# The start of a two-layer transformer kernel in another order: masks last, q and k weights first, one constant early, element 1 in between

**Profile.** The page is one execution under the profiler, slowest core; times in us unless marked ns, Lnnn a source line. Parts: engine busy times, 40 slices in busy tenths (PEclk is TensorE's granted clock), DMA queues, the critical chain, the costliest instruction groups (busy, mean ns, idle before and its releaser), DMA issues.

```text
span 881.0 us, 17680 instructions
## 1 busy us (share of the span) xinstructions
PE 719.4 (82%) x7091; PEld 282.1 (32%) x7097; DVE 697.1 (79%) x1207; ACT 578.9 (66%) x1123; POOL 143.6 (16%) x298
## 2 busy tenths in 40 slices
PE   4764899999999986768767999999999999985464
PEld 4431443334333433433422222222222222323353
DVE  7568877977797557498679999999999999784556
ACT  1132577677767675667733899899999898894141
POOL 5223000000000115243133000000000000013403
PEclk9975899999999999798966999999999999998587
DMA  9392010111010000000443010101001000000001
GB/s 281 105 267 85 3 40 17 26 39 40 13 29 3 4 2 1 0 1 1 169 88 140 3 38 3 39 4 38 22 20 39 2 3 4 3 1 1 1 1 48
DMA packets 25550, 35.68 MB, mean 41 GB/s; under 512 B 5705, under 2 KB 12580, under 8 KB 25124
## 3 DMA queue, kind: packets, MB, share of 16 engines
q1 hardware_dynamic: 25468, 34.55, 14.3%
HBM read 20.52 MB, written 14.02 MB: 39 GB/s over the span
## 4 chain that ended last, share of the span: by engine, by line
PE 45%; DVE 32%; ACT 9%; POOL 6%; issue 4%; DMA 2%; SPq 1%; POOLq 0%; ACTq 0%; another core or an unknown queue 0%; DVEq 0%
PE ps L1411 15%; DVE nmax L1063 12%; DVE nmax_far L1063 10%; PE ps L1383 10%; PE ps L1358 6%; ACT probs L807 4%; PE ps L1328 2%; PE ps L1435 1%; POOL rstd L554 1%; ACT OS L796 1%; PE ps L1392 1%; DVE bn L960 1%; DMA OS<-masks_in 1%; PE ps L1484 1%; PE ps L1525 1%
## 5 line engine op out<-in xcount | busy, mean ns | idle before, releaser
L807 ACT ACTIVATE probs<-ps 128x512 f32<-128x512 f32 (+1 forms) x832 | 437.9, 579 | 129.7 <-PE ps L1383 66.9
L1063 DVE TENSOR_REDUCE nmax<-ps 128x2 f32<-128x1024 f32 (+3 forms) x256 | 283.3, 1118 | 33.8 <-PE ps L1364 22.0
L1411 PE MATMUL ps<-probs,Vx 128*9 128x256 f32 x3328 | 249.9, 376 | 8.9 <-ACT OS L796 7.6
L1063 DVE TENSOR_REDUCE nmax_far<-ps 128x2 f32<-128x1024 f32 (+2 forms) x192 | 207.9, 1083 | 8.0 <-PE ps L1358 6.8
L1358 PE MATMUL ps<-TK,TQ 48*128 48x512 bf16 (+3 forms) x896 | 168.0, 379 | 35.8 <-DVE nmax L1063 18.1
L1383 PE MATMUL ps<-TQ,TK 51*128 51x512 bf16 (+3 forms) x896 | 161.1, 368 | 7.8 <-ACT probs L807 3.8
L1383 PEld LDWEIGHTS ps<-TQ,TK 51*128 51x128 bf16 x896 | 41.3, 93 | 167.4 <-ACT probs L807 149.2
L1411 PEld LDWEIGHTS ps<-probs,Vx 128*9 128x9 f32 x3328 | 51.7, 89 | 126.5 <-issue 63.3
L603 POOL TENSOR_TENSOR nmax<-nmax,zeros 128x16 bf16<-128x16 f32 x32 | 7.0, 220 | 480.2 <-DVE nmax L1069 412.5
L1358 PEld LDWEIGHTS ps<-TK,TQ 48*128 48x128 bf16 x896 | 44.8, 96 | 83.1 <-DVE nmax L1063 42.2
L1364 PE MATMUL ps<-half_bf 64*128 64x128 bf16 x512 | 37.3, 230 | 0.0
(11 more groups left out here) (226 smaller groups left out, 787.9 us busy)
## 6 DMA issues: line engine op xcount, KB each, us to landing
stack<-arena SPq DMA_DIRECT2D x8, 768.0 KB, 3.9
TQ<-stack SPq DMA_DIRECT2D x32, 192.0 KB, 3.6
TK<-stack SPq DMA_DIRECT2D x32, 192.0 KB, 4.4
stack<-arena SPq DMA_DIRECT2D x8, 512.0 KB, 4.0
stack<-arena SPq DMA_DIRECT2D x8, 256.0 KB, 2.6
arena<-down_in SPq DMA_DIRECT2D x1, 1536.0 KB, 6.5
X<-x_in SPq DMA_DIRECT2D x2, 512.0 KB, 5.3
TMP<-rope_in SPq DMA_DIRECT2D x1, 1024.0 KB, 9.4
```

The source lines that it names most:

```text
L807: act.activation(probs[:, s % 2, j, 0:width], ps[:, second_bank(L, n, s, j), 0:width], ACT.Exp, scale=SCALE).then_inc(exps, 1)
L1063: dve.tensor_reduce((nmax, nmax_far)[half][:, par, qt // 4, :, col], ps[:, at:at + 2, 0:plan.keys(jj)], AX.X, ALU.max, negate=True)\
L1411: ins = pe.matmul(ps[32 * j:32 * j + VW, VALUE_BANK, q0:q1], Vx[:, n, kt, j, :], probs[:, s % 2, j, off:off + q1 - q0], start=(first and p ...
```

**Starting point.**

| what | value |
|---|---|
| median of 3 runs | 883.0 us (879.91 to 884.33) |
| the profiled execution | 882.73 us, span 881.0 us |
| busy share PE, DVE, ACT, POOL | 82%, 79%, 66%, 16% |
| mean granted TensorE clock | 0.919 |
| PE busy, 0 to 13 us / 13 to 25 / 33 to 48 | 1.3 / 11.9 / 6.3 us |
| DVE busy, 62 to 75 us / 75 to 90 | 8.9 / 14.5 us |
| POOL busy, 62 to 75 us | 10.2 us |

**Task.**

```python
x = x + ln(attn0(ln(x)))            # x: (2, 1024, 128), 16 heads of 8
...
def attn0(x):                        # L = 64, DHE = 4
    q_lat = (x @ Wq_down).reshape(b, t, H, L)      # likewise k_lat, v_lat
    q_c = einsum('bthl,ld->bhtd', q_lat, Wq_up_c)  # likewise q_e, k_c, k_e, v
    q = concatenate([q_c, rope(q_e, cos, sin)], -1)
    k = concatenate([k_c, rope(k_e, cos, sin)], -1)
    att = softmax(where(causal, q @ k.T / sqrt(8), -inf))
    return (att @ v) @ Wc
```

**Modification.** SyncE loads the second element's x behind the down weights, and the masks behind the rope table. TensorE's transposes and ScalarE's first copy wait for the identity alone. The folds of q and k each signal by themselves; VectorE copies q's result, ScalarE k's. The fold of v comes behind the projections of element 0, in PSUM bank 0, and the transposes of element 1 come before the values. ScalarE takes the parts of element 0 in another order and copies element 1's transposed x before the last of them. GpSimd fills `TK` with ones as its second instruction, and splits the biases of the third branch behind the second maximum split of group 0 instead of before the first. SyncE places the first maximum before the last stores of element 1.

```diff
@@ block.sync
-            for b in range(B):
+            def load_x(b):
                 sp.dma_start(X[:, KT * b:KT * b + KT, :], ...).then_inc(sem(f"x_in{b}"), 16)
-            sp.dma_start(ident[:, :], a["ident"]).then_inc(sem("const_in"), 16)
+            load_x(0)
+            sp.dma_start(ident[:, :], a["ident"]).then_inc(sem("ident_in"), 16)
             for q, name in ((0, "upq"), (2, "upk"), (4, "upv")):
                 sp.dma_start(ups[:, q, :], a[name]).then_inc(sem("ups_in"), 16)
             sp.dma_start(down, a["down"]).then_inc(sem("down_in"), 16)
-            sp.dma_start(masks, a["masks"]).then_inc(sem("const_in"), 16)
+            load_x(1)
             sp.dma_start(rope, a["rope"]).then_inc(sem("rope_in"), 16)
+            sp.dma_start(masks, a["masks"]).then_inc(sem("masks_in"), 16)
...
+                restack(L, 1, range(2))
+                place_max(L, 0, 0)
+                restack(L, 1, range(2, 3))
                 if L == 0:
-                    restack(L, 1)
-                    place_max(L, 0, 0)
                     place_max(L, 0, 1)
-                else:
-                    restack(L, 1, range(2))
-                    place_max(L, 0, 0)
-                    restack(L, 1, range(2, 3))
@@ block.gpsimd
             pool.memset(neg_half[:, :], -0.5).then_inc(sem("pool_const"), 1)
+            pool.memset(TK[:, :, :, :], 1.0).then_inc(sem("pool_const"), 1)
             pool.wait_ge(sem("pool_const"), 1)
...
+                        if L == 0 and n == 0 and qh == 1:
+                            bias_parts()
...
-            constants = ((zeros[:, :], 0.0), (TK[:, :, :, :], 1.0), (Vx[:, :, :, :, :], 1.0),
+            constants = ((zeros[:, :], 0.0), (Vx[:, :, :, :, :], 1.0),
...
-            bias_parts()
             split_max(0)
@@ block.scalar
-            act.wait_ge(sem("const_in"), 32)
+            act.wait_ge(sem("ident_in"), 16)
             act.activation(ident_bf[:, :], ident[:, :], ACT.Copy).then_inc(sem("act_const"), 1)
-            act.activation(half_bf[:, :, :], masks, ACT.Copy).then_inc(sem("act_const"), 1)
...
             to_xnT("ln0", LN0_BANK, range(2))
+            act.wait_ge(sem("folded_ps"), 2)
+            act.activation(wqk[0][:, 1]..., bank(1)[:, 0:256]..., ACT.Copy).then_inc(sem("folded_k"), 1)
+            act.wait_ge(sem("masks_in"), 16)
+            act.activation(half_bf[:, :, :], masks, ACT.Copy).then_inc(sem("act_const"), 1)
             part(0, 0, 0)
+            part(0, 0, 1)
             part(0, 1, 0)
-            part(0, 0, 1)
+            to_xnT("ln0", LN0_BANK, range(2, CHUNKS))
             part(0, 1, 1)
             act.wait_ge(sem("v_ps0"), 1)
             for ins in values(0, 0, V_BANK[0][0]):
                 ins.then_inc(sem("v_done0"), 1)
-            to_xnT("ln0", LN0_BANK, range(2, CHUNKS))
@@ block.vector
             dve.wait_ge(sem("folded_ps"), 1)
-            for side in range(2):
-                dve.tensor_copy(wqk[0][:, side]..., bank(side)[:, 0:256]...).then_inc(sem("folded"), 1)
-            dve.tensor_copy(wv[0][:, :], bank(2)[:, 0:P]).then_inc(sem("folded"), 1)
+            dve.tensor_copy(wqk[0][:, 0]..., bank(0)[:, 0:256]...).then_inc(sem("folded"), 1)
             dve.wait_ge(sem("rope_in"), 16)
             rotate(0)
             rotate(1)
+            dve.wait_ge(sem("folded_ps"), 3)
+            dve.tensor_copy(wv[0][:, :], bank(0)[:, 0:P]).then_inc(sem("folded"), 1)
             last_part(0, 0)
@@ block.tensor
-            pe.wait_ge(sem("const_in"), 32)
+            pe.wait_ge(sem("ident_in"), 16)
             transpose_xn("ln0", LN0_BANK, range(2))
...
             for side in range(2):
                 for h in range(H // 2):
-                    pe.matmul(...)
+                    ins = pe.matmul(...)
+                ins.then_inc(sem("folded_ps"), 1)
+
+            pe.wait_ge(sem("xnT"), 2)
+            pe.wait_ge(sem("folded_k"), 1)
+            pe.wait_ge(sem("folded"), 1)
+            q_or_k(0, 0, QK_BANK[0][0]).then_inc(sem("qk_ps0"), 1)
+            q_or_k(0, 1, QK_BANK[0][1]).then_inc(sem("qk_ps0"), 1)
+
+            pe.wait_ge(sem("qk_full0"), 1)
             for h in range(H // 2):
-                ins = pe.matmul(ps[:, 2, 2 * DH * h:2 * DH * h + 2 * DH], down[:, 2, h, :], ups2[:, :, 4, :],
+                ins = pe.matmul(ps[:, 0, 2 * DH * h:2 * DH * h + 2 * DH], down[:, 2, h, :], ups2[:, :, 4, :],
                                 start=True, stop=True)
             ins.then_inc(sem("folded_ps"), 1)
-
-            pe.wait_ge(sem("folded"), 3)
-            pe.wait_ge(sem("xnT"), 2)
-            q_or_k(0, 0, QK_BANK[0][0]).then_inc(sem("qk_ps0"), 1)
-            q_or_k(0, 1, QK_BANK[0][1]).then_inc(sem("qk_ps0"), 1)
-
-            pe.wait_ge(sem("qk_full0"), 1)
+            transpose_xn("ln0", LN0_BANK, range(2, CHUNKS))
+
+            pe.wait_ge(sem("folded"), 2)
             values(0, 0, V_BANK[0][0]).then_inc(sem("v_ps0"), 1)
-            transpose_xn("ln0", LN0_BANK, range(2, CHUNKS))
```

More of the change, by code:

```diff
@@ L618, in _ @@
             inv_std("ln0", 3, 1)
-            constants = ((zeros[:, :], 0.0), (TK[:, :, :, :], 1.0), (Vx[:, :, :, :, :], 1.0),
+            constants = ((zeros[:, :], 0.0), (Vx[:, :, :, :, :], 1.0),
                          (bias3[:, :], 0.0), (ones3[:, :], 1.0), (ones_bf[:, :], 1.0), (nmax3_cols[:, :, :, :], 0.0))
-            assert len(constants) + 1 == POOL_CONSTS
+            assert len(constants) + 2 == POOL_CONSTS
             for dst, value in constants:
@@ L831, in _ @@
             to_xnT("ln0", LN0_BANK, range(2))
+            act.wait_ge(sem("folded_ps"), 2)
+            act.activation(wqk[0][:, 1].rearrange("p r (h d) -> p r h d", h=H),
+                           bank(1)[:, 0:256].rearrange("p (h r d) -> p r h d", h=H, r=2), ACT.Copy)\
+                .then_inc(sem("folded_k"), 1)
+            act.wait_ge(sem("masks_in"), 16)
+            act.activation(half_bf[:, :, :], masks, ACT.Copy).then_inc(sem("act_const"), 1)
             part(0, 0, 0)
+            part(0, 0, 1)
             part(0, 1, 0)
-            part(0, 0, 1)
+            to_xnT("ln0", LN0_BANK, range(2, CHUNKS))
             part(0, 1, 1)
@@ L1138, in _ @@
             dve.wait_ge(sem("folded_ps"), 1)
-            for side in range(2):
-                dve.tensor_copy(wqk[0][:, side].rearrange("p r (h d) -> p r h d", h=H),
-                                bank(side)[:, 0:256].rearrange("p (h r d) -> p r h d", h=H, r=2))\
-                    .then_inc(sem("folded"), 1)
-            dve.tensor_copy(wv[0][:, :], bank(2)[:, 0:P]).then_inc(sem("folded"), 1)
+            dve.tensor_copy(wqk[0][:, 0].rearrange("p r (h d) -> p r h d", h=H),
+                            bank(0)[:, 0:256].rearrange("p (h r d) -> p r h d", h=H, r=2))\
+                .then_inc(sem("folded"), 1)
             dve.wait_ge(sem("rope_in"), 16)
@@ L1524, in _ @@
                 for h in range(H // 2):
-                    pe.matmul(ps[:, side, 32 * h:32 * h + 32], down[:, side, h, :],
-                              ups2[:, :, 2 * side:2 * side + 2, :], start=True, stop=True)
-            for h in range(H // 2):
-                ins = pe.matmul(ps[:, 2, 2 * DH * h:2 * DH * h + 2 * DH], down[:, 2, h, :], ups2[:, :, 4, :],
-                                start=True, stop=True)
-            ins.then_inc(sem("folded_ps"), 1)
-            pe.wait_ge(sem("folded"), 3)
+                    ins = pe.matmul(ps[:, side, 32 * h:32 * h + 32], down[:, side, h, :],
+                                    ups2[:, :, 2 * side:2 * side + 2, :], start=True, stop=True)
+                ins.then_inc(sem("folded_ps"), 1)
             pe.wait_ge(sem("xnT"), 2)
+            pe.wait_ge(sem("folded_k"), 1)
+            pe.wait_ge(sem("folded"), 1)
             q_or_k(0, 0, QK_BANK[0][0]).then_inc(sem("qk_ps0"), 1)
@@ L1537, in _ @@
             pe.wait_ge(sem("qk_full0"), 1)
+            for h in range(H // 2):
+                ins = pe.matmul(ps[:, 0, 2 * DH * h:2 * DH * h + 2 * DH], down[:, 2, h, :], ups2[:, :, 4, :],
+                                start=True, stop=True)
+            ins.then_inc(sem("folded_ps"), 1)
+            transpose_xn("ln0", LN0_BANK, range(2, CHUNKS))
+            pe.wait_ge(sem("folded"), 2)
             values(0, 0, V_BANK[0][0]).then_inc(sem("v_ps0"), 1)
-            transpose_xn("ln0", LN0_BANK, range(2, CHUNKS))
             pe.wait_ge(sem("xnT"), CHUNKS)
```

**After the run.** The edit saved 1.3% of the run time.

The changed kernel took 870.39 us (median of 7 executions, 865.33 to 876.23) against 882.53 of the kernel before on the same chips: a ratio of 0.9874, 95% interval 0.9848 to 0.9899, so 12.1 us faster. In the profiled execution (873.32 us, slower than the median by 2.9) the span is 871.5 us against 881.0.

A forecast was written before the change was run, and what follows sets the result against it. Up to about 90 us the kernel was taken as a serial chain over all engines. 11 us at attention's first matmul plus 3 for the bias split made 14 off 883, so 869 us, 863 to 877 in 8 of 10 cases.

The forecast's parts named there:

- TensorE starts earlier and the fold of v leaves the stretch: Kernel start: masks no longer hold TensorE, q and k folds run from about 12 to 18.7, projections come 6.5 us earlier.
- The early fill of TK: Kernel start: the large constant, filled at the start, frees GpSimd and VectorE off the path; no term in the sum.
- Element 1 earlier: Projections of element 1: start near 37 us instead of 47.74, done 11 to 13 us earlier.
- the first step: Kernel start: q and k folds end at about 18.7 us, so the projections come 6.5 us earlier.
- The loads as the new limit: Attention's first matmul: loads issued from about 44 us limit it at about 51, 11 us earlier, not 12 to 13.
- The bias split behind the first two maxima: First maximum's turn: VectorE's idle 3.09 us goes, as the split of some 8 us meets slack; 3 us gained.
- Nothing but the shift from the first scores on: From the first scores to the end: only the earlier start carries through, 14 us in all.
- The other side: Late element-1 x and bias split delay VectorE and maxima, attention meets stores; 14 us given back, near 885; slower 0.03.

**Why the prediction was right, and where it was not.**

The change made the kernel 12.1 us faster (0.9874, 0.9848 to 0.9899). The main cause is the shorter serial start: the first scores of the second pass, from which on the order of the work is that of before but for the later bias split, come at 74.42 us and not at 88.73. The prediction had this mechanism and 869 us; 870.4 was measured.

- **TensorE starts earlier and the fold of v leaves the stretch, 6.5 us forecast.** The first projection, the first product of the transposed x with the folded weights, came 5.7 earlier (25.96 to 20.25). The size was near, the reason was not whole. The prediction named the masks as the limit; with the new loads and waits alone the kernel took 884.2 us, no gain, and its first projection came at 27.25.
- **The early fill of TK, a constant of 5.22 us on GpSimd, called off the path: this step failed.** It is on the path. GpSimd's constants hold VectorE's normalisations (8.69 us for four of them, 3.53 with the large fill gone ahead, 1.11 where no constant is written), and the copies of the folded weights stand behind them. Before, they ended at 23.52, just ahead of the folds at 24.93, and cost nothing; with the folds of q and k done at 18 they would hold everything. With the fill put back late the changed kernel took 875.4 us, 5.0 more, with TensorE idle for 6.68 us ahead of the first projection; 3.3 of the 5.0 stand at the first scores. With loads and early fill together on the kernel before, the first projection came at 22.59 and the time was 880.5 us. That 5.7 came out near 6.5 is partly luck: the change happens to hold both parts.
- **Element 1 earlier; with the first step 11 us at attention's first matmul.** It came 10.9 earlier, but by other terms. The projections of element 1 were to start near 37 and started at 39.0, largely as the values ahead of them took 3.78 us at a granted clock of 0.50 (2.05 at 1.00 before). The 2 us came back in the first eight matmuls of these projections, 3.85 us at 0.91 in place of 6.05 at 0.61: a size that was right by luck. Putting back the old order of element 1's transposes and copies, and of the parts of element 0, moved attention's first matmul by 3.1 us, 2.4 of them beyond the later start of that trace, and the time to 874.5. The loads as the new limit near 51 was a near miss: the rotation on VectorE released the first matmul, at 50.98. With the bias split moved back, where the rotations ended sooner, the releaser was the load of TK, at 50.14. The two limits end within a microsecond of each other.
- **The bias split behind the first two maxima, 3 us.** VectorE's wait for the turned first maximum fell from 3.09 to 0.17. With the split put back first TensorE waited for it for 3.68 us, and the way from the first matmul of attention to the first scores was 26.61 in place of 23.44: 3.2 us.
- **Nothing but the shift from the first scores on: this missed by some microseconds.** The profiled span fell by 9.5, not 14.3, and the medians by 12.1. Through the first attention 13.6 us or more stay. The first part of the mixture of experts then takes 50.13 us in place of 45.89 at a granted clock of 0.75 in place of 0.85, and the last stage, all that follows the second attention's last output, 85.95 in place of 83.56 at 0.71 in place of 0.76, with the busy times of VectorE, ScalarE and GpSimd unchanged. A second trace of the same kernel repeats the 50.13. It is not the earlier start as such that costs this: with the loads and waits alone the kernel starts as late as before, and its last stage takes 85.64 us at 0.71 all the same. In the eight traces taken, five last stages at 0.71 take 85.5 to 86.0 us, two at 0.76 take 83.6, and one at 0.77 takes 81.2. That the clock is the cause is argued from such rows, which agree in both directions; no run changed the clock alone. What makes it fall at other places in one kernel than in another stays open.
- **The other side** (late x of element 1 and a late bias split give everything back, 885) did not come. Some of it is real: x of element 1 lands at 12.27 and heads the chain to the first projection, and with the loads and waits alone, and nothing else of the change, the kernel took 884.2 us. The stores did take longer to land (medians of 7.1 and 7.0 us in place of 4.2 and 4.1), but none of them stands in the chain of waits of the changed kernel up to the first scores.

Rows of the kernel before and of the changed kernel, the constants beside the last four normalisations of element 1:

```profile
14.80 5.22 POOL L623 MEMSET TK<- 128x6144 bf16 x1
14.83 8.69 DVE L970 TENSOR_SCALAR XN<-X,mv,rstd 128x128 f32<-128x128 f32 x4 [0.21 <-POOL rstd L554]
19.95 2.02 POOL L623 MEMSET Vx<- 128x2304 f32 x1
```

```profile
16.21 2.02 POOL L626 MEMSET Vx<- 128x2304 f32 x1
16.24 3.53 DVE L977 TENSOR_SCALAR XN<-X,mv,rstd 128x128 f32<-128x128 f32 x4 [0.22 <-POOL rstd L555]
```

On the port that these waits are about: the Trainium skill, "SBUF — State Buffer", section "Who interferes with whom", says that a VectorE `tensor_scalar` in a two-port mode and a GpSimd instruction exclude each other for a whole instruction, whichever comes first. The traces agree: of the seven normalisations that the kernel before starts between 13.8 and 23.2 us, around its constants, the shortest took 0.329 us and the longest 8.12. That is longer than the longest of the constants, 5.22 us: the wait went on over the whole series of them. Not all work of VectorE waits so: in the changed kernel four of the statistics of x take 0.87 us beside the fill that runs until 5.98, and 0.87 with no constant beside them.

On the clock: the Trainium skill, "TensorE: Matmul & The Clock Gate", section "What's actually happening", has the low rate of 1.2 GHz as the default that activity releases. The projection of q takes 6.56 us in the changed kernel, after an idle time of 2.17, and the equal one of k right behind it 3.39, which agrees.

**What to carry to other kernels.**

Before a wait is called the limit, look at what ends next beside it on every engine, also at work that is hidden now: here the folds ended at 24.93 and a blocked VectorE at 23.52. Removing the wait for the masks alone was worth nothing, and with the early fill it was worth 3.4 us at that point; the early fill alone was not run, but by the trace the folds at 24.93 would have held the projection all the same. A constant written by GpSimd is not free beside VectorE's normalisations; write it while both wait for the first load. In a serial start, price a part by taking it out of the finished kernel and by putting it alone into the old one: the two answers differ when limits lie close. And read its worth at a point of the trace just behind it as well as in the time of the whole, since later stretches with the same instructions can differ by 5 us with the granted clock.

**What the runs showed of the hardware.**

Windows of the changed kernel over the projection of q and of k of element 0:

```profile
20.25:26.81 6.56, 6.56 (x9) 2.86 (x10) 0.00 (x0) 0.00 (x0) 0.00 (x0) 1.00 0.96 233
26.81:30.20 3.39, 3.39 (x8) 1.16 (x7) 3.25 (x3) 0.00 (x0) 0.00 (x0) 1.00 0.19 54
```

The profile prints a granted clock of 1.00 for both, though the same work takes 6.56 and 3.39 us, a factor of 1.94: by these durations the first stretch ran for most of its time at the lower of the two levels, 1.2 GHz of 2.4. DMA traffic is not what made it slow: in the kernel before the same two took 6.70 and 3.44 us with a DMA share of 0.14 and 0.01. In this part of the trace the durations say more than the printed clock. A waiting normalisation is also counted as busy: the 8.69 us of four VectorE instructions in the kernel before were almost all waiting, which hid the second limit in the profile's busy shares.
